# One recurrent block of a two-layer model on one core: all eight heads of layer 0 ahead of the experts, transposes joined, third block dissolved

## What was changed

In block A the heads loop runs over all eight before the experts, the tail of two heads behind the experts is gone, and the residual is added to whole tiles, the first four and the last two on DVE, two on POOL, each after its gather. The first four low halves of the transposed norm come before the statistics of the second half.

```diff
-            for n in range(EARLY):
-                if n + 1 < EARLY:
+            for n in range(NH):
+                if n + 1 < NH:
                     scores(n + 1)
                 outputs(n)
...
-            tail = range(EARLY, NH)
-            if tail:
-                scores(EARLY)
...
-            dve.wait_ge(s_done, TB)
+            dve.wait_ge(s_done, NH)
             for t in range(TB):
                 add_residual(t)
...
             norm1.statistics(dve, step, 0, lambda t: dve.wait_ge(x1_ready, t + 1))
             norm1.scales(dve, step, 0)
-            dve.wait_ge(s_done, NH)
-            for t in range(TB, TB + 2):
-                finish_late(t)
+            for t in range(TB + 2, NT):
+                add_late(t)
+            for t in range(TB):
+                norm1.low(dve, t)
             norm1.statistics(dve, step, 1, lambda t: dve.wait_ge(*late_ready(t)))
             norm1.scales(dve, step, 1)
-            for t in range(NT):
+            for t in range(TB, NT):
                 norm1.low(dve, t)
```

```diff
-        SC, TW, OB = (0, 1, 2, 0), 3, 7
+        SC, TW, OB = (0, 1, 2, 0), (3, 4, 2), 7
+        HT = (3, 4)
+        TURN_ORDER = (2, 0, 1)
...
+                    if SC[h] == TW[2] and not (isinstance(s, int) and s == 0):
+                        pe.wait_ge(pT_lo, CHUNKS * (s - 1) + 1)
                     mm3(pe, PS[:, SC[h], 0:WIN], [q[:, h, i * P:(i + 1) * P] for q in qT[b]], keys(b, i),
...
                     if stage_follows:
-                        turn_weights(gg, *following(pp, i), (0, 1))
+                        turn_weights(gg, *following(pp, i))
+                    if smalls:
+                        small_product(3)
                     out_project(gg, pp, i)
                     if i == TB - 1 and pair_follows:
                         turn_values(gg, pp + 1)
-                    if stage_follows:
-                        turn_weights(gg, *following(pp, i), (2,))
```

```diff
+                    elif i == 1:
+                        base(0)
+                    elif i == 2:
+                        turn_hidden(0)
+                        turn_hidden(1)
+                    else:
+                        for n in (3, 4):
+                            base(n)
+                            low_rank(n)
...
                     values(gg, pp, i)
...
+                    elif i == 1:
+                        base(1)
+                    elif i == 2:
+                        low_rank(0)
+                        low_rank(1)
+                        base(2)
+                        low_rank(2)
+                    else:
+                        for n in (5, 6, 7):
+                            base(n)
+                            low_rank(n)
...
+                    if not (ending and i == TB - 1):
+                        accumulate(gg, pp, i)
...
+                    if ending and i == TB - 1:
+                        add_x1(2)
+                        add_bias(5)
+                        add_x1(3)
+                        add_x1(4)
+                        add_bias(6)
+                        add_x1(5)
+                        add_bias(7)
+                        add_x1(6)
+                        last_rows(0)
+                        add_x1(7)
+                        last_rows(1)
```

More of the change, by code:

```diff
@@ L46 @@
 SMALL_PAD = 256
+X1_SLOTS = 3
 HIDDEN = -3.0e38
@@ L467, in _ @@
                                         None).then_inc(scattered, 16)
-            for n in range(TB, EARLY):
+            query_rows(TB)
+            value_low(1)
+            for n in range(TB + 1, NH):
                 query_rows(n)
@@ L598, in _ @@
             sigmoids(0)
[L599 removed]
+            run_heads(range(NH))
             def high_halves(j):
@@ L801, in _ @@
                     select_bias(j + 2)
[L803 to L809, removed]
             def add_residual(t):
@@ L992, in block_b @@
         wp, wo, attn = kept.wp, kept.wo, kept.attn
-        kT = [[sb(ctx, f"kT{b}_{s}", [P, T + 2 * P], F32R) for s in ("hi", "lo")] for b in range(BATCH)]
-        qT = [[sb(ctx, f"qT{b}_{s}", [P, GQ, T], F32R) for s in ("hi", "lo")] for b in range(BATCH)]
-        vT = sb(ctx, "vT", [P, T])
+        kT, qT = [None] * BATCH, [None] * BATCH
+        with ExitStack() as until_last_pair:
+            kT[0] = [sb(until_last_pair, f"kT0_{s}", [P, T + 2 * P], F32R) for s in ("hi", "lo")]
+            qT[0] = [sb(until_last_pair, f"qT0_{s}", [P, GQ, T], F32R) for s in ("hi", "lo")]
+        g = sb(ctx, "g", [P, NT, D])
+        x1 = [sb(ctx, f"x1_{i}", [P, D]) for i in range(X1_SLOTS)]
+        kT[1] = [sb(ctx, f"kT1_{s}", [P, T + 2 * P], F32R) for s in ("hi", "lo")]
+        qT[1] = [sb(ctx, f"qT1_{s}", [P, GQ, T], F32R) for s in ("hi", "lo")]
+        vT = sb(ctx, "vT", [P, T])
+        tbias, ntb = sb(ctx, "thr_bias", [P, 1]), sb(ctx, "thr_bias_minus", [P, 1])
+        ex, ad, sel = (sb(ctx, n, [P, NT, E1]) for n in ("ex1", "ad", "sel"))
+        th, m8, s8, z8 = (sb(ctx, n, [P, NT]) for n in ("th", "m81", "s81", "z8"))
+        bias = vT[:, :]
+        hw = raw[:, 1:3, :].rearrange("p i n -> p (i n)").rearrange("p (t n) -> p t n", t=NT)
+        scaled = raw[:, 3, :]
+        hT = wp[NPROJ - 2:NPROJ]
         v = [sb(ctx, f"v_{s}", [P, TB, DH], F32R) for s in ("hi", "lo")]
@@ L1016, in block_b @@
         small_full, small_done = sem("small_full"), sem("small_done")
+        x1_in, tb_in, bias_in = [sem(f"x1_in{i}") for i in range(X1_SLOTS)], sem("tb_in"), sem("bias_in")
+        c_dve, shifted, ex_ready, ad_ready = (sem(n) for n in ("c_dve", "shifted", "ex1_ready", "ad_ready"))
+        hw_ready, hT_full, hT_hi, hT_lo = (sem(n) for n in ("hw_ready", "hT_full", "hT_hi", "hT_lo"))
+        base_full, z_ready, g_ready, gated, summed, stored = (
+            sem(n) for n in ("base_full", "z_ready", "g1_ready", "gated", "summed", "stored"))
+        out_rows = A["out"].rearrange("(t p) d -> t p d", p=P)
+        wide = lambda u: u[:, :].unsqueeze(2).broadcast_to([P, NT, E1])
         SEQ = NPROJ + GQ
@@ L1104, in ffn_tiles, with small_bank, in_last @@
                 yield c, raw[:, c % RAW_SLOTS, 0:FFN_TILES[n][1]], FFN_TILES[n][2]
-        def small_products(pp, i, last):
-            return (2 * i, 2 * i + 1) if last and pp == PP - 1 else None
+        def small_bank(t):
+            return PJ if t < TB else PJ + t % 2
+        def in_last(pp, last):
+            return last and pp == PP - 1
         block = ctx.enter_context(nc.Block())
@@ L1131, in _, with load_x1 @@
                 sp.dma_start(raw[:, c % RAW_SLOTS, 0:width], src).then_inc(raw_in[c % RAW_SLOTS], 16)
+            def load_x1(n):
+                sp.dma_start(x1[n % X1_SLOTS][:, :], x1_rows[FFN_ORDER[n]]).then_inc(x1_in[n % X1_SLOTS], 16)
+            sp.wait_ge(v_turned, LAST_PAIR + 1)
+            sp.dma_start(bias, A["base_b"].partition_broadcast(P).rearrange("p o n -> p (o n)")).then_inc(bias_in, 16)
+            sp.wait_ge(x1_stored, 16 * NT)
+            sp.wait_ge(sb_full, GQ * TB * LAST_PAIR)
+            for n in range(X1_SLOTS):
+                load_x1(n)
+            for n, t in enumerate(FFN_ORDER[:-1]):
+                sp.wait_ge(summed, n + 1)
+                if n != HELD:
+                    sp.dma_start(out_rows[t], attn[:, t, :]).then_inc(stored, 16)
+                if n + X1_SLOTS < NT:
+                    load_x1(n + X1_SLOTS)
+            for n, (t, cols) in enumerate(((NT - 1, slice(0, D // 2)), (FFN_ORDER[-1], slice(0, D)), (NT - 1, slice(D // 2, D)))):
+                sp.wait_ge(summed, NT + n)
+                sp.dma_start(out_rows[t][:, cols], attn[:, t, cols]).then_inc(stored, 16)
+            sp.wait_ge(stored, 16 * (NT + 1))
         @block.gpsimd
@@ L1152, in norm_first, with hidden_rows, gate_rows @@
                                        ALU.mult, ALU.mult).then_inc(pr_first, 1)
+            def hidden_rows():
+                pool.wait_ge(ad_ready, 1)
+                pool.wait_ge(wb_lo, WB0 + ATTN_TILES + 2 * KD)
+                for b in range(BATCH):
+                    rows = slice(TB * b, TB * (b + 1))
+                    pool.tensor_tensor(hw[:, rows, :].rearrange("p t (e r) -> p t e r", e=E1),
+                                       kept.small[:, rows, E1 + 1:].rearrange("p t (e r) -> p t e r", e=E1),
+                                       ad[:, rows, :].unsqueeze(3).broadcast_to([P, TB, E1, R1]), ALU.mult).then_inc(hw_ready, 1)
+            def gate_rows(n):
+                t = FFN_ORDER[n]
+                pool.wait_ge(g_ready, n + 1)
+                if TB <= t < NT - 1:
+                    pool.wait_ge(wo_done, WD0 + TB * LAST_PAIR + t - TB + 1)
+                pool.tensor_tensor(attn[:, t, :], attn[:, t, :], g[:, t, :], ALU.mult).then_inc(gated, 1)
             def turn(gg, last):
@@ L1167, in turn @@
                         pool.tensor_tensor(halves[1], whole, f32(halves[0]), ALU.subtract).then_inc(wb_lo, 1)
+                    if in_last(pp, last) and i == 1:
+                        hidden_rows()
```

(178 more changed lines are left out.)

299 lines of the change are left out of this document (93 added, 206 removed).

## What the kernel has to compute

```python
x = L0_attn_x                                # (2, 512, 512)
xn = _layernorm(x)
s = _L0_attn_ref(xn, ...)                    # 4 heads x 2 batches, causal sigmoid(scores*4), no softmax
g = _silu(_L0_ffn_ref(xn, ...))              # 8 experts, each token takes its argmax expert, 512x512
x = x + s * g                                # called x1 below
xn = _layernorm(x)
s = _L1_attn_ref(xn, ...)                    # 32 query heads on 8 key/value heads, rope, softmax over
                                             # all keys with |i-j| >= 128, output projection Wo
g = _silu(_L1_ffn_ref(xn, ...))              # xn@W_base + b, plus 8 gated adapters of rank 16
x = x + s * g
```

## The kernel as it stood

| what | value |
|---|---|
| median of three runs | 1064.1 us (1063.06 to 1064.47) |
| the profiled execution's own time / its span | 1063.96 us / 1062.2 us |
| PE busy over the span | 979.7 us (92%) |
| DVE, ACT, POOL busy over the span | 784.5 us (74%), 538.9 us (51%), 478.6 us (45%) |
| PE busy of 10 us, 220 to 330 us, each ten | 9.80 to 10.00 us |
| PE busy, 150-160, 160-170, 170-180 us | 3.83, 5.40, 4.89 us (granted clock 0.91, 0.58, 0.77) |
| PE busy of 5 us, 1020-1025 and 1030-1035 us | 3.95 and 2.80 us |
| PE busy, 1050-1055 and 1055-1060 us | 3.34 and 0.25 us |
| first gather of expert rows issued, the eighth issued | 142.49 us, 151.78 us |
| DMA, 100 to 130 us (experts) | 401 to 403 GB/s |

### Its profile

One profiled execution on the slowest core, in us unless ns is written; L12 is line 12 of the kernel. 1 busy time (PEld: TensorE's weight loads), 2 busy tenths in 40 slices (PEclk: granted clock), 3 DMA queues, 4 the chain that ended last, 5 costly groups with the idle time before them and its releaser, 6 DMA issues. The chain is left out here.

```text
span 1062.2 us, 16929 instructions
## 1 busy us (share of the span) xinstructions
PE 979.7 (92%) x4989; PEld 824.4 (78%) x4989; DVE 784.5 (74%) x1683; ACT 538.9 (51%) x1218; POOL 478.6 (45%) x468
## 2 busy tenths in 40 slices
PE   4688966799999999999999999999999999999986
PEld 3577645578888888888888878888888888888975
DVE  6779867677878686868787868787778777787535
ACT  4559843445454544454455444545545454545522
POOL 1723452655444463546353635463544354443304
PEclk9899996999999999999999999999999999999998
DMA  9328961211100111011000100110111010001032
GB/s 333 114 70 292 402 228 69 77 40 41 31 21 11 41 30 33 1 51 31 21 21 31 30 22 22 30 31 21 31 30 31 11 40 23 7 4 40 10 90 80
DMA packets 36503, 67.49 MB, mean 64 GB/s; under 512 B 4381, under 2 KB 5417, under 8 KB 36409
## 3 DMA queue, kind: packets, MB, share of 16 engines
q1 hardware_dynamic: 32400, 57.90, 16.8%
q0 software_dynamic: 1280, 4.20, 1.2%
q10 hardware_dynamic: 2728, 4.24, 1.1%
HBM read 52.16 MB, written 14.16 MB: 62 GB/s over the span
## 5 line engine op out<-in xcount | busy, mean ns | idle before, releaser
L1144 POOL TENSOR_TENSOR ropes<-ropes 128x512 f32<-128x512 f32 x80 | 104.5, 1306 | 232.8 <-DVE ropes L1304 232.8
L1219 ACT ACTIVATE pr<-PS,nmax 128x384 f32<-128x384 f32 x256 | 146.6, 580 | 120.7 <-DVE nmax L1319 120.6
L1231 ACT ACTIVATE pT_hi<-PS 128x512 fp32r<-128x512 f32 x192 | 107.1, 593 | 161.1 <-PE PS L1454 161.1
L1340 DVE TENSOR_TENSOR pT_lo<-PS,pT_hi 128x512 fp32r<-128x512 f32 x192 | 126.7, 688 | 56.4 <-ACT pT_hi L1231 54.9
L66 PE MATMUL PS<-xT_hi,wp_hi 128*128 128x512 f32 x384 | 151.4, 394 | 10.3 <-DVE ropes L1304 5.3
L68 PE MATMUL PS<-xT_hi,wp_lo 128*128 128x512 f32 x384 | 151.9, 396 | 0.0
L67 PE MATMUL PS<-xT_lo,wp_hi 128*128 128x512 f32 x384 | 151.9, 395 | 0.0
L1304 DVE TENSOR_TENSOR ropes<-PS,sin 64x512 f32<-64x512 f32 x160 | 110.2, 689 | 5.0
L1454 PE MATMUL PS<-ident,pr 128*128 128x128 f32 x768 | 106.1, 274 | 6.4 <-issue 5.3
L1454 PEld LDWEIGHTS PS<-ident,pr 128*128 128x128 f32 x768 | 88.5, 140 | 29.3 <-issue 18.0
L66 PE MATMUL PS<-wo_hi,oT_hi 128*128 128x512 f32 x256 | 105.6, 413 | 0.0
(11 more groups left out here) (253 smaller groups left out, 2195.0 us busy)
## 6 DMA issues: line engine op xcount, KB each, us to landing
raw<-in_attn_w SPq DMA_DIRECT2D x80, 256.0 KB, 2.7
raw<-in_expert_w SPq DMA_DIRECT2D x32, 256.0 KB, 6.0
x<-in_expert_w SPq DMA_DIRECT2D x28, 256.0 KB, 6.1
x<-in_x SPq DMA_DIRECT2D x16, 256.0 KB, 5.1
x_slots<-y ACTq DMA_DIRECT2D x1, 3840.0 KB, 12.2
xn<-x_slots SPq DMA_DIRECT2D x15, 256.0 KB, 6.2
expert_out<-y SPq DMA_DIRECT2D x15, 256.0 KB, 6.6
x_spill<-x SPq DMA_DIRECT2D x8, 256.0 KB, 2.0
```

The source lines that it names most:

```text
L1144: pool.tensor_tensor(full[m % 2][:, :], full[m % 2][:, :], rot[m % 2][:, :], ALU.add).then_inc(roped, 1)
L1219: act.activation(pr[par][:, h, :], PS[:, SC[h], 0:WIN], ACT.Exp, bias=nmax[par][:, h:h + 1], scale=-1.0, accum_out=rsum[par][:, h:h + 1]). ...
L1231: act.activation(pT[0][:, c, :], PS[:, bank, :], ACT.Copy).then_inc(pT_hi, 1)
L1340: dve.tensor_tensor(pT[1][:, c, :], PS[:, bank, :], f32(pT[0][:, c, :]), ALU.subtract).then_inc(pT_lo, 1)
```

## On the chip

The kernel now needs 1.1% less time.

The changed kernel takes 1053.4 us (median of three runs, 1048.27 to 1053.98) against 1064.1 us (1063.06 to 1064.47): ratio 0.9887, 95% interval 0.9839 to 0.9936.

A forecast was written before the change was run, and what follows sets the result against it. PE was taken to bound the kernel from 220 us, chains through DVE, ACT and DMA around 140 to 187 us and after 1020 us; 3.5 + 5 + 7 = 15.5 us off 1064.1 gave about 1048.5 us, 8 in 10 between 1038 and 1058.

The forecast's parts named there:

- Joined transposes: 5 us: Attention stages: each burst of transposes saved gives PE about 0.1 us; over 48 stages, a gain of 5 us.
- Layer 0: net gain about 3.5 us: First block: the norm's first half ready some 5 us sooner, its second half about as before; net gain about 3.5 us.
- two heads ahead of the experts: Layer 0: one head takes 4.8 us, so experts and gathers start about 9 us later, the first gather near 152 us.
- The first residual: Layer 0, behind the experts: estimated near 155 us again, with DVE now free; before, DVE reached it at 154.44 us.
- Third block: 7 us: Kernel's end: the gate's chain hides behind attention and the tail shrinks from 8 to about 3 us; gain about 7 us.
- the two banks: Third block: 1 us taken off the gain for stalls in the two banks of the base products.
- The feared loss: Attention loop: DVE frees the bank shared with the scores late; 64 stages wait 0.3 us each, 19 us; slower: chance 0.06.

## Afterwards

### Why the prediction was right in sum and wrong in two of its three terms

The forecast was 1048.5 us, between 1038 and 1058: 3.5 us from the first block, 5 from the joined transposes, 7 from the third block. Measured was 1053.4 us. Two terms missed by 11.4 and about 6 us in opposite directions, so it is luck that the sum is so near. Between the two traces the front (up to the first transposes of a pair's values) lost 7.9 us, the 15 pairs from there to the last such transposes gained 10.9, and the rest behind them gained 7.6, with the work that changed its place counted.

The main cause of the measured gain: DVE's last normalisation of a stage goes ahead of the sine products of the rope instead of behind them. This alone, put on the kernel before, gave 10.1 us (1054.2 against 1064.3 us). Taken out of the changed kernel, it cost 7.5 us in the medians and 9.1 us in the pairs (774.4 against 765.3 us between the first and the last transposes of the values). Before, the normalisation came 1.4 us later and ran into POOL's rope sum, so it took 1.69 us instead of 0.75, and PE's transposes started 0.32 us late in the two stages of each pair where it did. That happened in 30 stages, 8.9 us in all, close to the 9.2 us by which the 15 pairs shrank with the order alone (from 770.2 to 760.9 us); with that order no burst was late. The Trainium skill, SBUF — State Buffer, section Who interferes with whom, says that VectorE and GpSimd share a pair of ports and that for a VectorE instruction in a two-port mode "Whoever issues first gets the shared pair for the whole instruction; the other fully blocks". The trace agrees: POOL's sum began at 579.81 us, DVE's normalisation at 579.96, and its first instruction took 1.36 us, where it takes 0.42 with the sine products behind it.

**"Joined transposes: 5 us" was the wrong term.** It read the 0.32 us between the first two matmuls behind a burst, 0.09 more than usual, as an overhead of each burst. The burst itself gives that back: from its start to the next matmul's start four transposes take 0.35 us, eight take 0.79, twelve take 1.23, so four more cost 0.44 each time and the first four cost 0.09 less. With two bursts again the pairs took 765.1 us against 765.3, and the kernel 1052.0 against 1053.4. The parted rope (the sine products behind the normalisation), which did the work, stood in the diff and was put at nothing in the sum. The sign of it was in the trace of before: an idle of 0.16 us ahead of the first burst, and DVE's normalisation ending 0.08 us after PE was due.

**"Layer 0: net gain about 3.5 us" had the wrong sign; the front lost 7.9 us**, and with the changed first block alone on the kernel before the kernel took 1071.6 us, 6.6 more. The step that failed is that two heads ahead of the experts cost twice 4.8 us and nothing else. The change also moves the low halves of the second batch's values on POOL from 35.75 us, ahead of the scatter, to 55.52 us, behind it. There they join the query sums in a train of eight POOL instructions without a gap, beside DVE's splitting of the third head. One DVE subtraction of 0.68 us took 10.96 us. The first residual, forecast near 155 us, started at 164.05 us. PE went idle beside the long subtraction: its granted clock was 0.50 in the ten us from 60, that is 1.2 GHz, with 5.21 us busy after 5.00 us busy in the ten before, where before it was 0.87 with 10.00 us busy. Windows of PE and the other engines of the changed kernel:

```profile
60.00:70.00 10.00, 5.21 (x18) 4.83 (x19) 8.27 (x11) 2.66 (x7) 4.09 (x4) 0.50 0.04 15
```

With only these four instructions put back the kernel took 1045.6 us, 7.8 us less than changed, and the front ended at 207.40 us instead of 215.55. Of these 8.1 us, 4.6 are there when the experts start; where the rest comes from stays open. The section of the Trainium skill named above also says that a VectorE instruction with two SBUF inputs contends with a GpSimd instruction that reads SBUF. Both the subtraction and the POOL instructions are such, and the trace agrees that the subtraction was held up; its 10.96 us span not one of these instructions (1.25 us each) but the whole train of eight.

What was estimated for the rest of the front was also too good. With the four instructions put back, the front ends at 207.40 us, where the kernel before has 207.63: 0.2 us gained, not 3.5, and less than the traces of one first block differ among themselves (206.2 to 208.8 us with that of before, 210.9 to 215.6 us with the changed one). In that run the experts' first low half starts 11.7 us later than before (89.42 against 77.77), not 9, and the first gather 10.6 us later (153.10 against 142.49). From the first gather to the first low half of the transposed norm it takes 21.6 us where it took 32.5, so the stretch behind the experts did get 10.9 us shorter, about what the later gather costs. Moving the heads only moved time.

**"Third block: 7 us" held.** From the last transposes of the values to the end it is 7.6 us shorter with the moved products counted, and the time from the last matmul's start to the end of DVE's last add went from 8.1 to 2.4 us, where 3 were forecast. PE idles 1.4 us in the stage after the gate (1.20 and 0.20 us ahead of 1015.87 and 1017.68 us), where 1 us was taken off for the two banks.

**The feared loss did not come.** The forecast's way to a slower kernel was that the bank shared by scores and transposes would hold up 64 stages by 0.3 us each. PE is busy for 20.00 of 20 us in every stretch of the pairs that was looked at, and the shared bank cost nothing that can be seen: the changed kernel has 759.3 us in the pairs, less 6.0 us for the products moved in, where the kernel before with the parted rope alone, without the shared bank, has 760.9.

With the first block of before and the rest of the change the kernel took 1045.4 us; with the changed first block and the values' low halves ahead of the scatter, 1045.6 us. The two can't be told apart, so the first block as changed brings nothing even without its loss. In that last kernel one DVE cast still took 5.49 us beside a train of four POOL sums, against 3.06 us beside two with the first block of before; what eight heads ahead of the experts would bring without that was not tried.

### What to carry to other kernels

Where one engine is busy 98% of the time, look at each of its small idle moments and ask which instruction of another engine ended just then; here one that held PE up by 0.32 us in 30 stages was worth 10.1 us, and a burst joined in 60 stages nothing. Keep long runs of GpSimd elementwise work away from the DVE instructions on the path, and place them where DVE waits: moving four such instructions out of a train of eight gave 7.8 us here. Before a cost is laid to a boundary, take the distance over the whole burst, for bursts of several lengths.

### What was not expected of the hardware

A DVE subtraction of 128x512 with both inputs in SBUF, 0.68 us alone, took 10.96 us beside eight GpSimd instructions in a row (9.80 us), and was not let in between them. It need not be a subtraction: in two other kernels with the changed first block it was a DVE cast, of 0.35 and 0.43 us alone, that took 10.48 and 10.63 us. With the values' low halves ahead of the scatter one cast took 5.49 us beside a train of 4.93 us, and in the kernel before one subtraction 3.27 us beside a train of 2.50 us. Elsewhere DVE does get in: at 37 to 41 us of the kernel before, three small DVE operations with two inputs beside such a train took 0.93, 1.19 and 0.93 us, none longer than one GpSimd instruction (1.25 us). What decides between the two was not tried. In the traces of all eight kernels the slow DVE instruction began while POOL was issuing the last indirect DMA ahead of the train; that is only seen, not shown to be the cause.

The order of DVE's sine products (1.41 us) and its normalisation (0.75 us) changed the time of the kernel by 1%, with the same work on every engine.
